# Reordering the start of a fused embedding kernel: text powers between the gathers, one text group ahead of the last weight batches, folds between the text normalisations

**Trace summary.** How to read it: one execution, slowest core, us unless ns; L and a number is a source line. 1 busy time by engine, 2 the same in 40 slices (tenths; PEclk the granted TensorE clock), 3 DMA queues, 4 the chain that set the end, 5 groups by cost and what they waited for, 6 DMA issues and landing times.

```text
span 268.7 us, 4561 instructions
## 1 busy us (share of the span) xinstructions
PE 235.0 (87%) x1486; PEld 195.9 (73%) x1486; DVE 176.6 (66%) x520; ACT 128.1 (48%) x299; POOL 70.6 (26%) x110
## 2 busy tenths in 40 slices
PE   1657999968999998799999999999999999998622
PEld 1114687467899997578879979889798797897611
DVE  5994998999979833414467497494674962845582
ACT  2103535143564514666548466666485665751210
POOL 7777870001511311101022050050310501203130
PEclk9999999999999999979999999999999999999775
DMA  5979999300000015000000100100101001001011
GB/s 141 276 253 232 203 218 205 51 0 4 1 2 0 0 28 92 0 0 2 0 4 0 39 5 0 44 0 3 41 0 44 0 1 44 2 16 30 0 44 45
DMA packets 11447, 13.92 MB, mean 52 GB/s; under 512 B 3367, under 2 KB 9928, under 8 KB 11048
## 3 DMA queue, kind: packets, MB, share of 16 engines
q1 hardware_dynamic: 9734, 11.53, 18.2%
q0 software_dynamic: 864, 1.77, 2.8%
q10 hardware_dynamic: 834, 0.42, 0.6%
HBM read 10.53 MB, written 2.36 MB: 48 GB/s over the span
## 4 chain that ended last, share of the span: by engine, by line
PE 66%; DVE 15%; DMA 5%; issue 5%; SPq 4%; ACT 2%; POOL 1%; POOLq 0%; DVEq 0%
PE bank L1208 20%; PE banks L1208 12%; PE bank L1110 10%; PE bank L1202 5%; DMA tr<-in_L_txt_trace_dram 5%; PE bank L1381 4%; PE bank L1307 4%; SPq L339 3%; PE bank L1304 3%; DVE wf_a L765 3%; PE bank L1391 3%; PE banks L1386 2%; DVE junk L783 2%; DVE wf_b L765 2%; PE banks L1167 1%
## 5 line engine op out<-in xcount | busy, mean ns | idle before, releaser
L1110 PE MATMUL bank<-ident,arena 128*128 128x128 f32 (+1 forms) x160 | 22.0, 276 | 6.9 <-DVE arena L790 3.7
L1110 PEld LDWEIGHTS bank<-ident,arena 128*128 128x128 f32 (+1 forms) x160 | 17.6, 132 | 11.1 <-issue 6.6
L1208 PE MATMUL bank<-wvoT_a,arena 128*128 128x192 f32 x94 | 24.3, 340 | 0.0
L1208 PE MATMUL bank<-wvoT_b,arena 65*128 65x192 f32 x94 | 23.7, 333 | 0.0
L652 POOL TENSOR_SCALAR arena<-arena 128x3 f32<-128x3 f32 x6 | 1.4, 236 | 79.1 <-DVE arena L959 79.1
L1202 PE MATMUL bank<-wfT,arena 128*128 128x192 f32 x128 | 22.0, 327 | 0.2 <-DVE wfT L881 0.2
L1208 PE MATMUL banks<-bdk,arena 128*128 128x128 f32 x144 | 19.9, 287 | 1.9 <-ACT arena L530 1.9
L1202 PEld LDWEIGHTS bank<-wfT,arena 128*128 128x128 f32 x128 | 20.6, 190 | 0.3 <-issue 0.3
L1208 PEld LDWEIGHTS banks<-bdk,arena 128*128 128x128 f32 x144 | 18.2, 201 | 2.2 <-ACT arena L530 2.2
L605 POOL DMA_INDIRECT rows<-in_L_txt_wte_dram,idx x18 | 17.5, 971 | 5.4 <-issue 5.4
L1208 PE MATMUL banks<-arena,bdq 128*128 128x384 f32 x48 | 18.8, 500 | 0.0
(11 more groups left out here) (273 smaller groups left out, 561.7 us busy)
## 6 DMA issues: line engine op xcount, KB each, us to landing
arena<-n_L_tok_proj_weight_dram SPq DMA_DIRECT2D x6, 480.0 KB, 6.6
xp<-in_x_dram SPq DMA_DIRECT2D x6, 432.0 KB, 23.0
out_dram<-rows SPq DMA_DIRECT2D x7, 192.0 KB
out_dram<-rows SPq DMA_DIRECT2D x9, 96.0 KB
xp<-in_x_dram SPq DMA_DIRECT2D x2, 408.0 KB, 22.5
rows<-arena SPq DMA_DIRECT2D x8, 96.0 KB, 2.8
wval<-in_L_txt_W_val_dram SPq DMA_DIRECT2D x1, 384.0 KB, 6.2
wp<-in_L_txt_W_proj_dram SPq DMA_DIRECT2D x1, 384.0 KB, 10.9
```

The source lines that it names most:

```text
L1110: return nc.tensor.transpose(dst, src, idt[lo:lo + n, lo:lo + n])
L1208: ins = nc.tensor.matmul(dst, a, b, start=(n == 0), stop=(n == len(pairs) - 1))
```

**Old kernel.**

| What | us |
|---|---|
| median of three runs | 269.83 |
| profiled execution, own time | 270.47 |
| its span | 268.7 |
| busy: TensorE products / VectorE / ScalarE / GpSimd | 235.0 / 176.6 / 128.1 / 70.6 |
| granted TensorE clock, mean share of full speed | 0.969 |
| first turn of text group 1 on TensorE | 36.27 |
| last text products of group 3 start | 48.48 |
| one copy folded into `wf_a` / one weighing, on VectorE | 1.5 / 1.3 |
| transfers of the image issued | 19.4 to 23.8 |
| image transfer, issue to landing, least / median / most | 18.0 / 23.0 / 27.0 |

**Task.**

```python
tn = (t - mu) * rsqrt(var + 1e-5) * ln_weight + ln_bias      # patches of 5 shifted images, 16x16x15
h_img = einsum('bnk,dk->bnd', tn, proj_weight) + proj_bias   # 16 x 64 x 192
tok = wte[x_txt]                                             # gather, 16 x 128 tokens of 192
Q, V = _ln(tok, ln_w, ln_b) @ W_proj.T, tok @ W_val.T        # 8 heads of 64
upd = einsum('bhip,bhiq->hpq', Q[:, :, :-2], V[:, :, 2:]) / denom
trace = 0.99 * trace0 + 0.1 * upd
h_txt = einsum('bhsp,hpq->bhsq', Q shifted by one, trace) @ W_out.T
h = concat([h_img, h_txt], 1)
h = h + linear_attention(_layernorm(h))
h = h + int8_ffn(_layernorm(h))
```

**Patch.** GpSimd computes the powers of text groups 0 and 1 between its gathers, after gathers 11 and 14. TensorE turns early batches 2 and 3 ahead of `spread(6)`, and takes text group 0 ahead of early batches 6 to 10; ScalarE's copies follow that order. VectorE normalises group 0 ahead of the statistics of group 1, takes the statistics of groups 2 and 3 together, and places the folds of `pw_a` between the weighings and the last normalisation.

```diff
 # ScalarE
+            for n in range(SPLIT):              # SPLIT = 6
+                early_out(n)
+            act.wait_ge(xhT_zeroed, 2)
+            text_turned(0)
+            for n in range(SPLIT, NE):
+                early_out(n)
+            for g in range(1, TT // 4):
+                text_turned(g)
 # GpSimd
+            nc.gpsimd.memset(half[:, :], -0.5).then_inc(half_ready, 1)
+            def scale_text(g):
+                pool.wait_ge(ts_ready, 4 * g + 4)
+                sl = slice(4 * g, 4 * g + 4)
+                link(nc.gpsimd.tensor_scalar(tve[:, sl], tmv[:, sl, 1], EPS, None, ALU.add))
+                nc.gpsimd.tensor_tensor(trs[:, sl], tve[:, sl], half[:, 0:4], ALU.pow).then_inc(tr_ready, 1)
             for t in range(TT + 2):
...
                 pool.indirect_dma_start(tok[:, t, :], None, wte,
                                         bass.IndirectOffsetOnAxis(idx[:, t:t + 1], 0)).then_inc(ldtok[t], 16)
+                if t == 11:
+                    pool.wait_ge(half_ready, 1)
+                    scale_text(0)
+                if t == 14:
+                    scale_text(1)
...
             for g in range(TT // 4):
+                if g >= 2:
+                    scale_text(g)
 # VectorE
-            for n in range(6):
-                weigh(n)
...
+            for n in range(4):
+                weigh(n)
             text_stats(0)
+            weigh(4)
+            weigh(5)
+            dve.wait_ge(xh_set, 1)
+            text_norm(0)
+            weigh(6)
             text_stats(1)
             text_weights()
-            text_norm(0)
-            weigh(6)
-            text_stats(2)
             text_norm(1)
             weigh(7)
+            text_stats(2)
             text_stats(3)
             text_norm(2)
-            weigh(8)
-            text_norm(3)
-            weigh(9)
             dve.wait_ge(wf_zeroed, 2)
             dve.wait_ge(bc_read, 8)
             fold(pw_a, wfa4, PATCH, (0, 1))
+            weigh(8)
+            text_norm(3)
+            fold(pw_a, wfa4, PATCH, (2,))
+            weigh(9)
+            fold(pw_a, wfa4, PATCH, (3,))
             weigh(10)
-            fold(pw_a, wfa4, PATCH, (2, 3))
+            fold(pw_a, wfa4, PATCH, (4,)).then_inc(wf_ready, 1)
             weigh(11)
-            fold(pw_a, wfa4, PATCH, (4,)).then_inc(wf_ready, 1)
             patch_centre(0)
 # TensorE
-            for n in range(7):
+            for n in range(6):
                 spread(n)
-            for n in range(2, NE):
+            early(2)
+            early(3)
+            spread(6)
+            for n in range(4, SPLIT):
                 early(n)
...
+            text_group(0)
+            for n in range(SPLIT, NE):
+                early(n)
+            for g in range(1, TT // 4):
+                text_group(g)
```

More of the change, by code:

```diff
@@ L258, in early_fusion_embed @@
         NE = len(EARLY)
+        SPLIT = 6
         LATE = [([(wf_a[:, (4 * k + j) * 128:(4 * k + j + 1) * 128], j * DA) for j in range(4)],
@@ L419, in _, with early_out @@
             norm_rows(act, 1)
-            for n, (what, src, dst) in enumerate(EARLY):
+            def early_out(n):
+                what, src, dst = EARLY[n]
                 act.wait_ge(wt_mm, n + 1)
@@ L430, in _, with text_turned @@
                     nc.scalar.copy(dst, bank[n % 2][0:parts, 0:cols]).then_inc(wt_evac, 1)
-            act.wait_ge(xhT_zeroed, 2)
-            for g in range(TT // 4):
+            def text_turned(g):
                 for k, (dst, parts) in enumerate(((xhT_a, DA), (xhT_b, DB + 1))):
@@ L606, in _ @@
                                         bass.IndirectOffsetOnAxis(idx[:, t:t + 1], 0)).then_inc(ldtok[t], 16)
-            nc.gpsimd.memset(half[:, :], -0.5).then_inc(half_ready, 1)
+                if t == 11:
[3 more added lines that the diff above has]
+                    scale_text(1)
             link(nc.gpsimd.memset(edge[:, :], 1.0))
@@ L611, in _ @@
             nc.gpsimd.memset(xc[:, :, PIX:PCH * 128], 0.0).then_inc(xc_padded, 1)
-            pool.wait_ge(half_ready, 1)
             for g in range(TT // 4):
[L614 to L617, removed]
+                if g >= 2:
+                    scale_text(g)
                 for n in (2 * g, 2 * g + 1):
@@ L736, in text_weights @@
                 ins.then_inc(wp_ready, 1)
-            dve.wait_ge(xh_set, 1)
             def text_stats(g):
@@ L1142, in _, with text_group @@
             pe.wait_ge(ld["nrow"], 48)
-            for n in range(7):
+            for n in range(6):
                 spread(n)
-            for n in range(2, NE):
+            early(2)
+            early(3)
+            spread(6)
+            for n in range(4, SPLIT):
                 early(n)
-            for g in range(TT // 4):
+            def text_group(g):
                 pe.wait_ge(xh_ready, g + 1)
@@ L1169, in _ @@
                                            start=(t == 0), stop=(t == TT - 1))
-            ins.then_inc(c_mm, 1)
+                if g == TT // 4 - 1:
+                    ins.then_inc(c_mm, 1)
+            text_group(0)
[3 more added lines that the diff above has]
+                text_group(g)
             def text_rows(p):
```

**Predicted.** VectorE and what it waits for bound the kernel around the change. Gather 15 landing near 35.7 us plus about 16.6 us of VectorE work put the centring near 52.3 us, gaining about 1.1 us: 268.7 us, within 266.0 to 271.3 us.

**Outcome.** Run time went up by 1.0%.

The changed kernel took 270.54 us (median of six runs, 269.32 to 272.91 us); the kernel before, run beside it, took 268.73 us (six runs). The ratio is 1.0102, with a 95% interval of 1.0064 to 1.0141: about 1% slower. Some executions of a kernel are slower as a whole; every ratio here leaves those out, so it isn't the quotient of the two medians. The profiled execution took 272.77 us with a span of 271.0 us, and its mean granted TensorE clock was 0.942 instead of 0.969.

What follows compares the result with a forecast made beforehand.

Steps and rivals of the forecast that it cites:

- the gather comes later: Powers ahead of GpSimd's last gathers move gather 15's issue from 21.91 to about 25.2 us; queueing leaves landing near 35.7 us.
- the centring moves the end: The patch stage hangs on VectorE's first patch centring, at 53.38 us before; every microsecond it moves should move the end.
- the way from the landing to the centring: On VectorE behind gather 15: statistics, normalisations, folds and weighings, about 16.6 us, bringing the centring near 52.3 us.
- The other side: Gather 15's landing shifts by the whole 3.3 us, to 38.2 us; centring at 54.8 us, kernel about 271.2 us.

**Why the prediction was wrong.**

**The main cause.** The prediction was a gain of 1.1 us, to 268.7 us, with the first patch centring at 52.3 us. The change made the kernel 1.0% slower (interval 0.6 to 1.4%) because TensorE ran out of work around the third of the four text groups and its clock fell to half. The normalisation of that group stands behind gather 15, the last one that the text statistics wait for, which landed at 36.45 us. Inside the group TensorE spreads layer norm weights into a buffer that weighing 8 on VectorE frees, and weighing 8 was moved behind two folds of 3.0 us. TensorE waited 2.79 us for the one and 2.33 us for the other; behind the first wait, from 38.4 us to about 48.2 us, the granted clock was 0.50 (1.2 GHz), and the group took 10.4 instead of 4.2 us. The spreads behind it came late, VectorE waited 1.86 and 0.54 us for them, and the first patch centring, on which the patch stage hangs, started at 55.05 instead of 53.38 us. Products that nothing reads, put into those two waits, held the clock full there: the centring came at 52.82 us and the kernel took 0.9989 of the time before (0.9938 to 1.0041). The loss was gone, with the late gather, the order and the wait for weighing 8 left as they were.

The Trainium skill, page "TensorE: Matmul & The Clock Gate", section "HAM oscillation — how this bites in real kernels", tells of a kernel whose TensorE falls back to the slow clock in every wait for data. The trace agrees in part: 0.50 was granted behind the idle 2.79 us, but a wait of 2.31 us in the same place, with weighing 8 ahead of the folds, left the clock full.

**Right: the gather comes later, and the centring moves the end.** The prediction said that the powers push gather 15 from 21.9 to about 25.2 us, that queueing swallows part of that, and that it would land near 35.7 us. It was issued at 25.40 us and landed at 36.45 us, 0.75 us later than said. With the second power behind all gathers it was issued at 23.42 us and landed at 36.69 us: an earlier issue brought no earlier landing, as far as one trace of each kernel can show it. The prediction also said that the end follows the centring. From the centring to GpSimd's second last power, some 191 us on, the traces before and after agree within 0.1 us, so the 1.67 us reach that far in full.

The Trainium skill, page "DMA: Bandwidth & Descriptors", section "Queues, rings and completion order", says that each transfer engine takes turns between the queues that have work for it. Landings that follow the backlog more than the issue would fit that; no run here shows the turns themselves.

**Wrong: the way from the landing to the centring.** This is the step that failed. The prediction summed VectorE's own work behind the landing, 16.6 us, let it run without a gap, and had no term for TensorE's clock. The work measured 16.2 us, but the way took 18.6 us (36.45 to 55.05), since 2.40 us of waits for spreads came in. The whole sum: a centring predicted at 52.3 us, plus 0.75 for the landing, less 0.4 of work, plus 2.40 of waits, is the measured 55.05 us. With the two waits filled and the clock full the same way took 16.4 us (36.42 to 52.82) without a gap. So the sum of the work was right; taking TensorE as ahead of VectorE throughout held only at the full clock, and the prediction never asked which VectorE instruction TensorE waits for.

**The other side was named, but for another reason.** It forecast 271.2 us if the gather's landing moved by the whole 3.3 us, to 38.2 us. The landing did not move so far, and the time came out near that by the half clock: that the two numbers are close is luck.

**What the early powers cost by themselves.** With the powers between the gathers and every other engine in the old order the kernel was 0.7% slower (0.2 to 1.1%). Gather 15 landed at 38.08 us and the centring came 0.71 us later. TensorE, made to wait 2.94 instead of 2.11 us for the centred window, turned it at half the clock, and the patch stage took 1.24 us more. That the half clock makes up those 1.24 us was not tested by a run. The interval overlaps that of the whole change, so the runs don't show whether the rest of the change adds to the loss. With the clock held full the whole change brings no gain that can be measured.

**Where the gain lay.** With the first two folds put into VectorE's wait for the gathers, the landing stayed at 36.35 us, the centring came at 49.85 us and the kernel took 0.9890 of the time before (0.9809 to 0.9972). The changed kernel had 5.7 us of idle VectorE ahead of the landing and put the folds behind it.

**What stays open.** One trace of the changed kernel shows the half clock in that text group; whether its other five executions had it there isn't known. Their times go with the mean granted clock (0.942: 272.8 and 272.9 us; 0.970: 269.3 and 269.4 us), but that clock also takes in the end of the kernel, where one stretch of the same work took 10.89, 12.54 or 13.13 us by the clock granted there. Ahead of that stretch the changed kernel's trace is 1.73 us (0.6%) behind the trace before, and the one with the filled waits 0.61 us ahead of it; how much of the difference in median time comes from the end of the kernel isn't shown. Moving weighing 8 alone ahead of the folds gave 1.0002 (0.9951 to 1.0054). In its one trace, of its longest execution, the wait for weighing 8 went but waits in the next text group came, so it doesn't price that wait alone.

**What to carry to other kernels.**

When work is moved on one engine, list what each moved instruction releases elsewhere: weighing 8 was the release of a spread, and 3.0 us of folds ahead of it kept TensorE waiting. Put work that waits for nothing ahead of a late transfer, not behind it. Ask of a wait on TensorE not only what it costs by itself but what the half clock behind it would cost: here the same waits, filled with products that nothing reads, cost nothing that could be measured.

**What the runs showed of the hardware.**

- The clock fell in or behind idle stretches of 2.79 us (changed kernel), 3.21 us (second power behind the gathers) and 2.94 us (powers between the gathers, the old order elsewhere). Waits of 2.11 us (kernel before, ahead of the first centred window's turn) and 2.31 us (weighing 8 put ahead of the folds, in front of group 2) left it full. But in that last kernel it fell in text group 3 behind two waits of only 1.53 and 1.69 us with eight turns between them, so the length of a single wait doesn't settle it.
- Over the kernels run here the issue of gather 15 ranged from 21.91 to 26.55 us, and its landing from 34.8 to 38.08 us. Issues at 23.42, 25.07, 25.30 and 25.40 us landed between 36.3 and 36.7 us, but one at 25.04 us (weighing 8 put ahead of the folds) landed at 37.67 us.
- Between GpSimd's last two powers the same work took 10.89, 12.54 or 13.13 us at a granted clock of 1.00, 0.86 or 0.76. The kernel before had 12.54 us, the changed one 13.13 us, the one with TensorE's waits filled 10.89 us.
- TensorE also starts slowly: eight turns took 1.91 us at 30.90 us in the kernel before, and 1.04 us from 36.27 us on, though the granted clock's column shows 1.00 in both places. After the change, text group 0's turns took 1.91 us at 22.23 us, and the batches behind it ran at the short durations from 27.60 us on.
